# Storing each result tile through two queues in a one-layer transformer block on eight cores

### Which function is being tuned?

```python
x = L0_attn_x                                    # (8, 256, 128), float32
x = x + _L0_attn_ref(_layernorm(x, axis=-1), L0_attn_w_qkv, L0_attn_w_out)

def _L0_ffn_ref(x, ln1_g, ln1_b, w1, b1, ln2_g, ln2_b, w2, b2):
    h = layer_norm(x, ln1_g, ln1_b)
    h = jnp.einsum('bsd,hd->bsh', h, ternary_quant(w1)) + b1
    h = jax.nn.gelu(h, approximate=False)
    h = layer_norm(h, ln2_g, ln2_b)
    out = jnp.einsum('bsh,dh->bsd', h, ternary_quant(w2)) + b2
    return out
x = x + _L0_ffn_ref(_layernorm(x, axis=-1), ...)
```

### What was edited?

The store on SyncE covers partitions 0 to 63 of a tile (D is 64). A new function on ScalarE stores partitions 64 to 127, and is called for both tiles after the last gelu. The final wait counts four transfers in place of two.

```diff
@@ block.sync
             for f in range(QT):
                 sp.wait_ge(y_ready, f + 1)
-                sp.dma_start(out_tiles[:, QT - 1 - f], y[:, f]).then_inc(stored, 16)
-            sp.wait_ge(stored, 16 * QT)
+                sp.dma_start(out_tiles[0:D, QT - 1 - f], y[0:D, f]).then_inc(stored, 16)
+            sp.wait_ge(stored, 32 * QT)
@@ block.scalar
+            def store_lower(f):
+
+                act.wait_ge(y_ready, f + 1)
+                act.dma_start(out_tiles[D:, QT - 1 - f], y[D:, f]).then_inc(stored, 16)
...
             gelu(1, 1)
             gelu(1, 2)
             gelu(1, 3)
+            store_lower(0)
+            store_lower(1)
```

### What does the profiler show before the change?

How to read it: one execution, slowest core, us unless ns; L and a number is a source line. 1 busy time by engine, 2 the same in 40 slices (tenths; PEclk the granted TensorE clock), 3 DMA queues, 4 the chain that set the end, 5 groups by cost and what they waited for, 6 DMA issues and landing times.

```text
span 49.5 us, 1216 instructions; the slowest of 8 cores (48.7 to 49.5 us)
## 1 busy us (share of the span) xinstructions
PE 43.7 (88%) x384; PEld 38.1 (77%) x384; DVE 35.5 (72%) x148; ACT 30.7 (62%) x101; POOL 26.5 (53%) x42
## 2 busy tenths in 40 slices
PE   0899999596999999999999999999999999999500
PEld 0899894284858998687999898989888896999300
DVE  0053967379999999999497997988984744856620
ACT  3600550727994979799999999999089107171000
POOL 4705330140499956297807987660999994040400
PEclk9999999999999999999999999999999999999998
DMA  0494799999300000000000000000000000000101
GB/s 0 112 205 98 163 293 316 285 336 337 136 2 0 0 0 13 7 0 7 0 0 0 0 13 0 0 0 0 0 0 0 13 0 0 0 0 0 53 1 52
DMA packets 1573, 3.02 MB, mean 61 GB/s; under 512 B 160, under 2 KB 1056, under 8 KB 1568
## 3 DMA queue, kind: packets, MB, share of 16 engines
q1 hardware_dynamic: 1568, 2.96, 20.6%
HBM read 2.83 MB, written 0.13 MB: 60 GB/s over the span
## 4 chain that ended last, share of the span: by engine, by line
PE 69%; DMA 14%; DVE 4%; SPq 3%; issue 3%; ACT 3%; DVEq 0%
DMA w_sb<-w_qkv 14%; PE bank L770 12%; PE bank L785 12%; PE bank L759 10%; PE bank L806 8%; PE bank L836 4%; PE bank L846 4%; PE bank L830 4%; PE bank L745 3%; PE bank L736 2%; PE bank L737 2%; PE bank L738 2%; PE bank L746 2%; PE bank L747 2%; SPq L226 2%
## 5 line engine op out<-in xcount | busy, mean ns | idle before, releaser
L273 POOL TENSOR_TENSOR probs<-probs,inv_total 128x512 f32<-128x512 f32 (+1 forms) x16 | 13.6, 865 | 9.2 <-DVE inv_total L520 9.1
L368 ACT ACTIVATE probs<-probs,neg_max 128x256 f32<-128x256 f32 (+1 forms) x32 | 14.3, 453 | 1.5 <-DVE neg_max L513 1.5
L513 DVE CUSTOM_DVE_ANT_0 probs<-bank,mask 128x256 f32<-128x256 f32 (+1 forms) x32 | 9.8, 348 | 0.7 <-PE bank L759 0.6
L770 PE MATMUL bank<-ident,probs 128*128 128x128 f32 x48 | 7.5, 279 | 0.0
L759 PE MATMUL bank<-qk 64*128 64x256 f32 (+1 forms) x64 | 6.6, 340 | 0.2 <-DVE qk L504 0.2
L770 PEld LDWEIGHTS bank<-ident,probs 128*128 128x128 f32 x48 | 5.4, 141 | 1.3 <-issue 0.5
L368 ACT ACTIVATION_READ_ACCUMULATOR probs<-probs,neg_max 128x1 f32 x32 | 6.3, 196 | 0.0
L785 PE MATMUL bank<-probsT,v_sb 128*64 128x128 f32 x96 | 6.1, 277 | 0.0
L852 PE MATMUL bank<-ident 128*128 128x128 f32 x24 | 4.7, 370 | 1.4 <-POOL ident L240 1.4
L340 ACT ACTIVATE w_hi<-w_sb 128x128 fp32r<-128x128 f32 (+2 forms) x8 | 2.9, 407 | 4.9 <-DMA w_sb<-w_qkv 4.9
L759 PEld LDWEIGHTS bank<-qk 64*128 64x128 f32 x64 | 4.6, 186 | 1.6 <-DVE qk L504 0.6
(11 more groups left out here) (92 smaller groups left out, 81.3 us busy)
## 6 DMA issues: line engine op xcount, KB each, us to landing
w_sb<-w_qkv SPq DMA_DIRECT2D x1, 768.0 KB, 8.4
wo_sb<-w_out SPq DMA_DIRECT2D x1, 512.0 KB, 9.4
wf_sb<-w_ffn SPq DMA_DIRECT2D x1, 512.0 KB, 10.2
w_sb<-w_qkv SPq DMA_DIRECT2D x2, 192.0 KB, 4.0
w_sb<-w_qkv SPq DMA_DIRECT2D x1, 384.0 KB, 6.7
x_sb<-x SPq DMA_DIRECT2D x1, 128.0 KB, 2.1
out<-y SPq DMA_DIRECT2D x2, 64.0 KB, 1.7
col_sb<-columns SPq DMA_DIRECT2D x1, 71.0 KB, 9.4
```

The costliest lines, as they stand in the source:

```text
L273: nc.gpsimd.tensor_tensor(p_, p_, inv_total[:, s].unsqueeze(2).to_broadcast([P, 2, keys(s)]), ALU.mult).then_inc(probs_ready, 1)
L368: nc.scalar.activation(p_, p_, ACT.Exp, bias=neg_max[:, s, h:h + 1], scale=-1.0, accum_out=total[:, s, h:h + 1]).then_inc(exp_done, 1)
L513: nc.vector.tensor_tensor_reduce(out=probs[:, s, h, 0:k], in0=ps_score[s][h], in1=mask[:, 2 * P - k:], scale=1.0, scalar=MASKED, op0=ALU.a ...
L770: last = nc.tensor.transpose(ps_T[c][:, o:o + P], probs[:, s, h, kt * P:(kt + 1) * P], ident[:])
```

### What were the times without the change?

| what | value |
|---|---|
| time, median of 3 runs | 51.6 us (51.52 to 51.61) |
| profiled execution, its own time | 51.56 us |
| span of its slowest core (core 7) | 49.5 us |
| spans of its eight cores | 48.7 to 49.5 us |
| busy share of TensorE, VectorE, ScalarE, GpSimd | 88%, 72%, 62%, 53% |
| bytes moved by DMA | 3.02 MB |
| largest parts of the chain that ended last | TensorE 69%, DMA 14% |

### What was predicted before the run?

The second store, issued at 47.44 and landing near 49.1 us, was taken to set the end. Gains of 0.04 and 0.05 to 0.1 us against a 0.03 us wait gave near 0.1 us: 51.6 becomes 51.5 us, range 51.3 to 51.8.

### What happened to the run time?

Change in run time: +0.83%.

| | before | after |
|---|---|---|
| time, median of 6 runs | 51.59 us (51.42 to 51.72) | 51.99 us (51.87 to 52.15) |
| ratio, 95% interval | | 1.0083 (1.0059 to 1.0107) |
| span of the slowest core in the profiled run | 49.5 us (core 7) | 50.0 us (core 5) |
| start of the last y to the end of the span, mean of 8 cores | 2.35 us | 2.78 us |

The kernel became slower by 0.40 us. It grew by 0.43 us, on every core: 2.30 to 2.45 us before, 2.73 to 2.81 us after. That accounts for the change. The last y itself starts at 46.78 us before and 46.93 us after, mean of the cores; among all the kernels of this study that mean lies between 46.78 and 46.99 us, whatever their stores are, so it isn't an effect that these profiles can show.

The account below looks back on a forecast made before the run.

Parts of the forecast that it names:

- Where the change acts: At the kernel's end, after the last y: only the second tile's store counts; splitting the first neither gains nor costs.
- That half the store is issued sooner: Issue of the last store, 0.344 us: it depends little on size, so half the store gives back about 0.04 us.
- That the second queue would fill idle DMA time: Last store's 0.4 us of movement, engines about half busy: a second queue might fill the idle half, gaining 0.05 to 0.1 us.
- The wait on a second transfer: At the program's end: one more transfer to wait for, the later of two ending it, costing about 0.03 us.
- The rival: Last store: the lower half lands 0.2 to 0.34 us behind, giving 51.85 us; slower by over 0.2% had chance 0.27.
- its first form: Last store's lower half: ScalarE's queue, never used by the kernel before, answers later than SyncE's; 51.85 us.
- its second: Last store's two halves: the queues' descriptors are made one after the other, the lower landing about one issue behind; 51.85 us.

### Why was the prediction wrong?

It forecast 51.5 us, a gain near 0.1 us, with a range of 51.3 to 51.8; measured are 51.99 us against 51.59 us before, a loss of 0.40 us.

**Where the change acts: right.** The prediction said that only the second tile's store lies on the path that sets the end and that the split of the first is hidden. With only the first tile split, and the last one stored whole, the time from the start of the last y to the end of the span, called the tail here, was 2.32 us, against 2.35 us before and 2.78 us with both split.

**That half the store is issued sooner: this step failed, and it is one half of the loss.** The prediction took the issue's duration from size alone: 128 KB in 0.42 us, 64 KB in 0.344 us, so 32 KB should give back 0.04 us. A transfer of 64 partitions took 0.467 us to issue, 0.12 us more than one of 128, and its first bytes moved about 1.1 us behind the start of the issue in place of 0.8. Storing only one half of each tile, with nothing beside it, made the tail 2.55 us: 0.20 us more than for the whole tile. With the tile split by columns, so that each transfer has the same 32 KB on 128 partitions, the issue was back at 0.34 us. A line through two sizes was carried to a shape that no row had shown. The trace of the kernel before also held loads that fit no such line, one of 512 KB and one of 71 KB (issued with other loads still under way):

```profile
3.19 0.43 SPq L227 DMA_DIRECT2D wo_sb<-w_out  x1
4.64 0.84 SPq L229 DMA_DIRECT2D col_sb<-columns  x1
```

Why 64 partitions are slower was not found out; the cost comes before the first byte, in the issue and behind it.

**That the second queue would fill idle DMA time: this step failed, and it is the other half.** The idle half of the engines' time was thought to be worth 0.05 to 0.1 us. From the first packet to the last, the bytes took 0.34 to 0.43 us before and 0.54 to 0.58 us after, so they became slower. The packets took no longer than with one half alone, 28 to 29 ns; each half needs 0.30 to 0.38 us for half of the bytes, and ScalarE's began to move 0.17 to 0.27 us behind SyncE's. It landed after 2.0 to 2.1 us, where the same half alone on the same queue landed after 1.8 us. That is another 0.20 us of tail. The wait on a second transfer had been put at 0.03 us.

**The rival: its first form is refuted, its second came nearest.** It said that ScalarE's queue might answer late, or that the two queues' descriptors are made one after the other, with 51.85 us. The whole tile stored through ScalarE's queue took 51.61 us, with an issue of 0.34 us and a tail of 2.34 us, so the queue is not slow. The lag between the halves is real, 0.24 to 0.27 us between the landings, where the rival named 0.2 to 0.34 us. Whether it comes from descriptors (the orders for the single packets) made one after the other is not shown. The rival lacked the 0.20 us that a half costs alone.

The main cause of the measured 0.40 us is thus that the last store became two transfers of 64 partitions. With SyncE's half alone the tail is 0.20 us longer than before, with ScalarE's half alone it is 0.03 us longer still, and the pair adds 0.20 us, since the second transfer's bytes come later; the sum, 0.43 us, agrees with the time. Splitting the work over two queues did save something compared with two transfers on one: with both halves on SyncE's queue the kernel took 52.46 us. But the store that it replaced was one transfer, which is quicker than either.

The Trainium skill says of this split, in "DMA: Bandwidth & Descriptors", section "Rules for kernel authors", that two transfers to disjoint partition halves serialize, since both spread over all 16 DMA engines, and that one transfer of 128 partitions is to be used. By that rule the change has nothing to gain, and the runs agree with the advice. Serialized movement is at most a part of the reason: the halves moved together for 0.21 us on four cores and for only 0.03 us on the other four, and half of the loss is there with one half alone.

The Trainium skill says in "DMA: Bandwidth & Descriptors", section "Issuing engines are not separate DMA queues", that issuing from several engines only saves the issuing time. This case agrees: with both halves on SyncE's queue the two issues took 1.10 us, on two queues 0.50 us, and the tail is 0.40 us shorter.

### What carries over to other kernels?

A last store of 64 KB is mostly waiting, not moving: here 0.8 us to the first byte, about 0.4 us of bytes, 0.3 to 0.5 us to the landing. Splitting it aims at the middle only, and by partitions it made the first part 0.3 us longer and held the second transfer back besides. So keep such a last store in one transfer over all 128 partitions; if it must be split, split the columns (51.71 us) rather than the partitions (51.99 us). And before a duration is scaled with size, look for a row that has the new shape.

### What did the runs show of the hardware?

- For the last tile, a store of 64 partitions x 128 numbers was issued in 0.467 us and one of 128 partitions x 128 or x 64 numbers in 0.344 us; the first bytes came at about 1.1 and 0.8 us. It holds for both queues and both halves (ScalarE's lower half alone: 0.48 us). For the first tile the issue by 64 partitions took 0.53 to 0.54 us on both queues when no other was issued with it, and by 128 partitions 0.35 to 0.38 us.
- Half of the bytes on 64 partitions moved in 0.30 to 0.38 us, the whole tile in 0.34 to 0.43 us.
- Two issues that start together on the two queues are hardly slower than alone: 0.47 and 0.50 us for the halves by partitions, 0.34 and 0.37 us by columns. The lag is seen in the bytes (0.17 to 0.27 us by partitions, 0.11 us by columns) and the landings (0.24 to 0.27 us and 0.16 to 0.32 us).
- The second of two issues on one queue took longer than the first, 0.58 to 0.60 us against 0.467 us for the last tile. This was not looked into.
- ScalarE's queue stored a whole tile as quickly as SyncE's: tails of 2.34 and 2.35 us.
